# K and its scan one step earlier, and the exponential table ahead of the tiles, in a fused RWKV and mixture-of-experts kernel

**Profile.** One profiled execution on the slowest core, in us unless ns is written; L12 is line 12 of the kernel. 1 busy time (PEld: TensorE's weight loads), 2 busy tenths in 40 slices (PEclk: granted clock), 3 DMA queues, 4 the chain that ended last, 5 costly groups with the idle time before them and its releaser, 6 DMA issues.

```text
span 365.2 us, 9176 instructions
## 1 busy us (share of the span) xinstructions
PE 314.2 (86%) x2796; PEld 238.5 (65%) x2796; DVE 298.8 (82%) x959; ACT 217.7 (60%) x414; POOL 179.5 (49%) x200
## 2 busy tenths in 40 slices
PE   2786999999998999997787989999999999996750
PEld 1252584775746757567464879999899999992320
DVE  2799999999899999999797659999787888870595
ACT  1606658577486674866824657777677777760053
POOL 0020114562644627436266657777777777773210
PEclk9955999999999999999998999999999999999695
DMA  7402002040220301201003337423533231112935
GB/s 214 146 0 86 3 29 90 8 118 22 59 89 6 108 32 58 87 0 39 24 24 101 87 87 165 109 68 97 138 87 97 66 92 51 41 36 69 351 100 173
DMA packets 30698, 29.72 MB, mean 81 GB/s; under 512 B 4524, under 2 KB 25261, under 8 KB 30528
## 3 DMA queue, kind: packets, MB, share of 16 engines
q1 hardware_dynamic: 26112, 20.66, 20.6%
q0 software_dynamic: 4544, 8.54, 7.0%
HBM read 17.34 MB, written 12.75 MB: 82 GB/s over the span
## 4 chain that ended last, share of the span: by engine, by line
PE 40%; DVE 39%; issue 6%; ACT 5%; POOL 4%; DMA 4%; DVEq 0%; SPq 0%; POOLq 0%; ACTq 0%
PE ps L550 14%; PE ps L532 14%; DVE inverse L868 4%; DVE state L846 3%; DVE state L837 3%; PE ps L517 3%; DVE state L818 2%; POOL ap_ L1385 2%; DMA xt<-in_xT 2%; ACT x L670 2%; PE ps L445 2%; PE ps L615 2%; PE ps L436 2%; DVE bst L923 2%; POOL num L1391 2%
## 5 line engine op out<-in xcount | busy, mean ns | idle before, releaser
L1441 POOL DMA_INDIRECT routed_y<-ys,unit_id x78 | 81.3, 1043 | 26.8 <-issue 25.3
L445 PEld LDWEIGHTS ps<-sh_raw,hid 128*128 128x128 f32 x512 | 65.3, 192 | 16.1 <-ACT hid L691 6.4
L1409 POOL DMA_INDIRECT sorted_x<-rows,slot x64 | 66.9, 1045 | 17.9 <-issue 15.8
L445 PE MATMUL ps<-sh_raw,hid 128*128 128x128 f32 x512 | 68.0, 278 | 5.0 <-ACT hid L691 5.0
L691 ACT ACTIVATE hid<-ps 128x512 f32<-128x512 f32 x64 | 37.5, 597 | 37.2 <-PE ps L436 37.1
L550 PE MATMUL ps<-rt_w,relu 128*128 x936 | 59.1, 219 | 0.2
L532 PE MATMUL ps<-ux,rt_w 128*128 128x256 f16 x468 | 57.5, 273 | 0.0
L550 PEld LDWEIGHTS ps<-rt_w,relu 128*128 128x128 f16 x936 | 55.6, 98 | 1.6 <-issue 0.5
L1302 DVE SCALAR_TENSOR_TENSOR relu<-hid,relu 128x512 f16<-128x512 f32 x78 | 54.4, 698 | 2.7
L436 PE MATMUL ps<-x1t,sh_w 128*128 128x512 f16 x192 | 51.8, 386 | 0.0
L532 PEld LDWEIGHTS ps<-ux,rt_w 128*128 x468 | 44.0, 98 | 5.1
(11 more groups left out here) (167 smaller groups left out, 466.4 us busy)
## 6 DMA issues: line engine op xcount, KB each, us to landing
xs<-sorted_x SPq DMA_DIRECT2D x39, 132.0 KB
rt_w<-routed_y SPq DMA_DIRECT2D x8, 512.0 KB, 7.4
xt<-in_xT SPq DMA_DIRECT2D x8, 256.5 KB, 3.2
stage<-in_w_rt SPq DMA_DIRECT2D x8, 256.0 KB, 2.8
raw_proj<-in_w_rt SPq DMA_DIRECT2D x8, 256.0 KB, 3.4
out<-base SPq DMA_DIRECT2D x8, 256.0 KB, 2.3
routed_y<-ys,unit_id POOLq DMA_INDIRECT x78, 2.4
sorted_x<-pad SPq DMA_DIRECT2D x9, 132.0 KB
```

The source lines that it names most:

```text
L445: mm = nc.tensor.matmul(Y[:, t * C:(t + 1) * C], HID[f % 4][:, t * P:(t + 1) * P], sh_raw[:, 1, f * P:(f + 1) * P], start=(f == 0 and t == ...
L1409: g_.indirect_dma_start(sorted_x, bass.IndirectOffsetOnAxis(ap=slot[c.par][:, k, t:t + 1].bitcast(U32), axis=0), rows[c.par][:, t, :], Non ...
L1441: g_.indirect_dma_start(routed_y, bass.IndirectOffsetOnAxis(ap=unit_id[:, n % MR, k:k + 1].bitcast(U32), axis=0), ys[n % YR][:, k, :], Non ...
```

**Old kernel.**

- median of three runs: 368.21 us (366.81 to 368.26)
- profiled execution: 367.03 us, span 365.2 us
- granted TensorE clock, mean: 0.95
- TensorE busy: 314.2 us, 86%
- VectorE busy: 298.8 us, 82%
- ScalarE busy: 217.7 us, 60%
- chain that ended last: TensorE 40%, VectorE 39%, issue 6%, ScalarE 5%

**Computes.**

```python
k, v, r = (einsum('btc,dc->btd', mix_i, W_i) for i in ("key", "value", "receptance"))
def step(carry, kv_t):                    # _wkv, over 1024 tokens, per channel
    p, q, o = carry
    no = maximum(o, u + kt);  A = exp(o - no);  Bc = exp(u + kt - no)
    y = (A * p + Bc * vt) / (A * q + Bc)
    no2 = maximum(w + o, kt); A2 = exp(w + o - no2); B2 = exp(kt - no2)
    return (A2 * p + B2 * vt, A2 * q + B2, no2), y
x = layernorm(x + einsum('btc,dc->btd', sigmoid(r) * wkv, W_output))
shared = sum over 2 experts of gelu(x @ Wfc_sh) @ Wproj_sh
routed = top 2 of 8 experts, weights by a softmax over their scores
out = layernorm(x + shared + routed)
```

**Modification.** On TensorE, K of the chunk two ahead is made behind the last first-layer product of the shared experts and ahead of their last two second-layer products; the first step, which has no shared experts, keeps its place. On VectorE, `scan_max` is cut in two: the scan moves from the head of the next step to the place ahead of `split_rows`, the differences stay at the head. On ScalarE, one eighth of the columns of the state's exponential comes ahead of the layer norm's tiles, and brings the table with it; the other seven eighths and the second exponential come behind the tiles, and both are ahead of the copy of the turned rows, which stood between them before.

```diff
@@ TensorE, step
+                    if f == SF - 1 and q is not None and k is not None:
+                        mix_k(k)
                     if q is not None:
                         if f > 0:
                             shared_proj(q, f - 1)
...
-                if k is not None:
+                if q is None:
                     mix_k(k)
@@ ScalarE
-            def exps_state():
-
-                nc.scalar.activation(expd[:, :, 0, :], relu[:, :, 0, :], ACT.Exp, scale=-1.0).then_inc(exp_state, 1)
+            def exps_state(part=slice(0, CH)):
+
+                ins = nc.scalar.activation(expd[:, :, 0, part], relu[:, :, 0, part], ACT.Exp, scale=-1.0)
+                if part.stop == CH:
+                    ins.then_inc(exp_state, 1)
@@ ScalarE, step
+                if n is not None:
+                    act.wait_ge(relu_done, n.n * 2 + 2)
+                    exps_state(slice(0, CH // 8))
                 if c is not None:
                     normalise(c)
                 if n is not None:
-                    act.wait_ge(relu_done, n.n * 2 + 2)
-                    exps_state()
+                    exps_state(slice(CH // 8, CH))
+                    exps_out()
                 if c is not None:
                     copy_turned(c)
-                if n is not None:
-                    exps_out()
                 if n is not None:
                     gates(n)
@@ VectorE, scan_max becomes scan_k (carry, scan) and differences (both differences)
@@ VectorE, step
-            def step(c, q, n):
+            def step(c, q, n, k):
                 if n is not None and q is not None:
                     dve.wait_ge(relu_done, n.n * 2)
-                    scan_max(n)
+                    differences(n)
...
                 if c is not None:
                     low_weights(c)
+                    if q is not None and k is not None:
+                        scan_k(k)
                     split_rows(c)
+                    if q is None:
+                        scan_k(k)
```

More of the change, by code:

```diff
@@ L810, in scan_max, with scan_k @@
             def scan_max(c):
+                scan_k(c)
+                differences(c)
+            def scan_k(c):
                 S = state[c.par]
@@ L818, in scan_max, with differences @@
                 v.tensor_tensor_scan(S[:, 0, 1:CH + 1], w_row[:, :], K, S[:, 0, 0:1], ALU.add, ALU.max).then_inc(o_done, 1)
+            def differences(c):
+                S = state[c.par]
                 dve.wait_ge(o_done, c.n + 1)
@@ L1284, in _ @@
             assert count[0] == PREP_ALL - 1, count[0]
-            step(Chunk(0, 0), None, Chunk(0, 1))
-            step(Chunk(0, 1), Chunk(0, 0), Chunk(1, 0))
+            step(Chunk(0, 0), None, Chunk(0, 1), Chunk(1, 0))
+            step(Chunk(0, 1), Chunk(0, 0), Chunk(1, 0), Chunk(1, 1))
             with dve.Fori(1, CHUNKS // 2 - 1) as h:
[L1288 to L1292, removed]
+                step(Chunk(h, 0), Chunk(h - 1, 1), Chunk(h, 1), Chunk(h + 1, 0))
+                step(Chunk(h, 1), Chunk(h, 0), Chunk(h + 1, 0), Chunk(h + 1, 1))
+            step(LAST0, Chunk(CHUNKS // 2 - 2, 1), LAST1, None)
+            step(LAST1, LAST0, None, None)
+            step(None, LAST1, None, None)
             def unit_split(n):
```

**Outcome.** About level: a run takes 0.47% less time than it did.

The kernel after took 364.96 us (median of 15 runs, 363.77 to 367.24), the kernel before 367.85 us (median of 15, 366.21 to 368.26). The ratio is 0.9953, with a 95% interval of 0.9935 to 0.9970: 1.7 us less (0.0047 x 367.85), between 1.1 and 2.4. The medians lie further apart, by 2.9 us, and mislead: eight of the 15 executions after took 363.77 to 364.96 us, seven took 366.42 to 367.24, and none lies between, so the median is the top of the lower group, and the ratio is the better figure. The forecast was 0.6 us less and 367.6 us.

What follows compares the result with a forecast made beforehand. VectorE was taken to bound the loop over chunks; five boundaries at zero plus 0.6 us won at the last chunk but one, off 368.21 us, gave 367.6 us, range 365.9 to 369.4.

Steps and rivals of the forecast that it cites:

- The most to win per boundary: Chunk boundary on VectorE: the scan fits where 0.13 us was idle, no work goes away, so at most 0.13 us won.
- K might come too late: Chunk boundary: K stands at 101.75 to 102.4, VectorE free at 101.91; each of five gives 0.15 us won to 0.4 lost.
- 370.2: Strongest way to slower: input late at every boundary, scan holds up split and turn, 0.5 us at each of five, 370.2 us.
- The later turn of the rows on TensorE: Next chunk's first products on TensorE come about 1.3 us later; absorbed, since TensorE waits for the gelu there.
- the tiles' delay behind the table load: ScalarE's table load ahead of the tiles delays them some 0.85 us, which the scan covers in the loop.
- The last chunk but one was to win 0.6 us: No scan follows there; VectorE's 1.08 us wait behind table load and exponential goes, the split starts later: 0.6 us won.

**Why the prediction had the direction right and the size too small.**

The main cause of the measured gain is VectorE's chain at the chunk boundaries. Five of them take 1.14 us less in the new order (115.64 us, the mean of four traces, against 114.50), the last chunk but one 0.25 less, and the first step about 0.16 more, 1.2 us in all. Timed with products of constants in TensorE's idle time at three places where its clock was low in some traces and not in others, the new order took 363.91 us and the old one 365.07, 1.16 us apart. The measured 1.7 us (1.1 to 2.4) holds that figure; the rest is not the boundaries'.

The forecast had the direction right for another reason: all of its 0.6 us was to come from the last chunk but one, which gave 0.25, and the boundaries, which gave 1.14, stood in its sum at zero. That the direction came out right is in the main luck.

**The most to win per boundary was put at the 0.13 us in which VectorE was idle.** This step failed. One boundary won 0.39 us, and the five averaged 0.23 even with a late input in them. At the boundary that won 0.39 the forecast put the split of the normalised rows (`split_rows`) 1.4 us later behind the weights and the differences no earlier; the split came 1.25 us later and the first difference 0.39 earlier. The idle time between the end of one instruction and the start of the next is not what a wait costs. In both traces an instruction that waits for nothing starts some 0.08 us before the recorded end of the one ahead (0.60 us after the start of one that takes 0.68). The split that waited for ScalarE's normalised tiles came 0.82 us behind the start of a 0.69 us instruction; the one in its place, which doesn't wait, comes after 0.60. And the difference that needs the scan's result started 1.32 us after the scan did, the split now behind the scan 1.20. The forecast saw neither the 0.08 us nor the dependence that the new order undoes. The Trainium skill's page "VectorE: DVE Perf Modes", section "The DRAIN you can't avoid", says that in a row of eight copies a semaphore after each cost nothing extra. This case differs, as a wait for the result just made costs 0.12 us here, and the measurement decides. The same section adds that an operation that isn't held starts earlier; the 0.08 us fit that.

**K might come too late, so each boundary was put between 0.15 us won and 0.4 lost, at zero in the sum.** The risk was real: at one of five boundaries K's product started only 3.7 us after the issue of its input, VectorE stood 0.69 us, and the step was 0.19 us longer than before. At the other four nothing of that kind outweighed the gain (0.29, 0.34, 0.38 and 0.30 us). Zero was the wrong term because the gain it was set against was too small. (The forecast's figures are also loose in two places: 0.15 us won is more than the 0.13 it called the most, and 367.6 plus five times 0.5 is 370.1, not 370.2. Neither moves its result.)

**The later turn of the rows on TensorE was to be absorbed, and the scan was to cover the tiles' delay behind the table load.** Both held, but only together. With ScalarE's order alone the kernel took 371.86 us, since the split waited 1.2 us for the tiles six times. With K and the scan moved alone it took 367.56 us, ratio 1.0005, since the second exponential, behind the copy of the turned rows, kept VectorE waiting 1.0 us over five boundaries.

**The last chunk but one was to win 0.6 us.** It was 0.25 (24.01 to 23.76 us). The new place of the table load took away VectorE's wait of 1.08 us, and the new place of the second exponential another of 0.98 that the forecast did not count. But the tiles came later, and VectorE waited 1.18 us for them and 0.77 for the router's product.

**What the forecast left out: TensorE's clock.** In the trace before, the first six products of the last chunk took 2.70 us at a granted clock of 0.52; after, 1.46 at 1.00, with the same idle time ahead of them (1.55 and 1.57 us). With products of constants in that gap the old order, otherwise unchanged, dropped to 365.31 us, 0.9951 of itself, as much as the whole change won. Two more traces have that gap unfilled: the six products took 2.72 us with K and the scan moved alone, and 1.45 with ScalarE's order alone. So the clock was low in the two traces with ScalarE's old order and high in the two with the new one, and four traces can't tell chance from an effect of that order. A comparison of two single traces would have credited the change with 2.4 us, of which the clock at this one place was 1.26. The new order opened a place of its own for the same loss: TensorE stands 2.65 us at the last chunk but one instead of 1.53. Three traces have that gap unfilled: in the whole change the clock stayed at 1.00 behind it, with ScalarE's order alone it was 0.64, and in the new order with products at the last chunk alone it was 0.50 and the chunk took 25.41 us instead of 23.76. Such a loss in some executions would part the times of the new order into two groups, as the 15 executions are parted (eight up to 364.96 us, seven from 366.42). That it is the cause is not shown: the means of the groups lie 2.2 us apart, the loss in the trace was 1.65, and no trace was taken of the slower group. How often the clock falls at each place in either order is not shown by one trace per kernel, so whether the remaining half microsecond of the measured difference is the clock's chance or an effect of the new order stays open.

**What to carry to other kernels.**

Where an engine runs without pause, read the distances from start to start, not the gaps: moving an independent instruction in behind one whose result is needed next won 0.12 us each time (1.32 against 1.20 from the start of a scan), and taking a wait out won 0.22 where the gap showed 0.13. A reorder of several engines may gain only as a whole: here ScalarE's half alone cost 4.5 us, the other half alone won nothing, and together they won. When two kernels differ by a microsecond, look for stretches in which TensorE's clock differs between their traces, and time both with those gaps filled before the gain is put down to the change.

**What was not expected of the hardware.**

After the same idle time and the same work, TensorE was granted 1.2 GHz in one execution and 2.4 in another: at the last chunk a clock of 0.52 against 1.00. It was so at three places, for 1.26 us (last chunk), 1.65 us (last chunk but one, new order) and 0.88 us (last sums). The Trainium skill's page "TensorE: Matmul & The Clock Gate", Part 1, says that where the clock turns is variable from run to run of one kernel; the traces here, one for each kernel, fit that.

A low clock cost nothing where TensorE was not awaited: with products at the last chunk alone the old order had a clock of 0.55 from 179.5 to 181.5 us, and the chunk took 24.01 us as in the traces without it.

Products of constants that nobody reads, 14 of them in two gaps, were worth 1.8 us to the old order (0.0049 x 367.37; the interval is 1.0 to 2.7), as much as the change. The eight ahead of the turn held nothing up: they ended 0.26 us before its rows were ready.
